# W_hh times h in a recurrent scan: six bf16 matmuls on a split h replaced by one fp32 matmul

### Which function is being tuned?

```python
def step(carry, x):                       # x = layernorm(input), h0 = cond
    h, stopped = carry
    stop = jnp.logical_or(stopped, jnp.mean(x) == 0)
    logits = jnp.concatenate([x, h]) @ W_attn.T + b_attn
    aw = jax.nn.softmax(logits)
    applied = aw @ enc
    comb = jax.nn.relu(jnp.concatenate([x, applied]) @ W_comb.T + b_comb)
    h_new = jnp.tanh(comb @ W_ih.T + b_ih + h @ W_hh.T + b_hh)
    out = h_new @ W_out.T + b_out
    ...
```

### What does the change do?

The second tanh of every pair, the split of h on VectorE and the three parts of W_hh are gone. W_hh times h is one fp32 matmul in every pair, which waits for the last tanh of its group (`h_kept`), as that still reads the PSUM tile that the matmul begins to overwrite.

```diff
         h = [sb(f"h{g}", [P, BG]) for g in range(2)]
-        h16 = [sb(f"h16{g}", [P, 2, BG], F16) for g in range(2)]
-        WP = {n: sb(n + "_parts", [P, 3, C], BF16) for n in ("WcxT", "WhhT")}
+        WP = {"WcxT": sb("WcxT_parts", [P, 3, C], BF16)}
...
-            for name in ("WcxT", "WhhT"):
+            for name in ("WcxT",):
                 part = WP[name]
...
-                if begin and end:
-                    dve.wait_ge(S(f"h_kept{a}"), ta_)
-                    tt(h16[a][:, 1], h[a][:], h16[a][:, 0], ALU.subtract).then_inc(S(f"h_split{a}"), 1)
...
-                    act.activation(h16[a][:, 0], psH[a], ACT.Tanh, bias=b_h[:])
                     act.activation(to, psH[a], ACT.Tanh, bias=b_h[:]).then_inc(S(f"h_kept{a}"), 1)
...
                 if begin:
                     if end:
-                        pe.wait_ge(S(f"h_split{a}"), ta_)
-                        for i in range(3):
-                            for k in range(2):
-                                mm(psH[a], WP["WhhT"][:, i], h16[a][:, k], start=(i + k == 0), stop=False,
-                                   skip_group_check=True)
-                    else:
-                        mm(psH[a], W["WhhT"], h[a][:], start=True, stop=False, skip_group_check=True)
+                        pe.wait_ge(S(f"h_kept{a}"), ta_)
+                    mm(psH[a], W["WhhT"], h[a][:], start=True, stop=False, skip_group_check=True)
```

### Where does the old version spend its time?

The page is one execution under the profiler, slowest core; times in us unless marked ns, Lnnn a source line. Parts: engine busy times, 40 slices in busy tenths (PEclk is TensorE's granted clock), DMA queues, the critical chain, the costliest instruction groups (busy, mean ns, idle before and its releaser), DMA issues. The chain is left out here.

```text
span 1421.1 us, 35476 instructions
## 1 busy us (share of the span) xinstructions
PE 1056.6 (74%) x11032; PEld 828.7 (58%) x11032; DVE 784.6 (55%) x2928; ACT 595.3 (42%) x1536; POOL 475.7 (33%) x964
## 2 busy tenths in 40 slices
PE   2369999999999963675766537536544699999997
PEld 2356777777777753424445325325334588888886
DVE  7453444444444366758647667667675455555554
ACT  1712333333333342535767567558554322222221
POOL 4047777761000022003953663663566100000000
PEclk9566999999999976588766665666655699999999
DMA  3000000000000011021000000000000000000001
GB/s 155 1 1 0 0 0 0 0 0 0 0 0 0 0 45 59 1 81 68 1 0 1 1 0 1 1 0 2 1 0 1 1 1 0 0 0 0 0 0 59
DMA packets 2434, 17.08 MB, mean 12 GB/s; under 512 B 848, under 2 KB 976, under 8 KB 1360
## 3 DMA queue, kind: packets, MB, share of 16 engines
q1 hardware_dynamic: 2384, 16.52, 3.0%
HBM read 14.42 MB, written 2.10 MB: 12 GB/s over the span
## 5 line engine op out<-in xcount | busy, mean ns | idle before, releaser
L1035 PE MATMUL bank<-zT_high_,weights_halves 128*128 x512 | 165.0, 403 | 11.0 <-ACTq L266 11.0
L338 ACT ACTIVATE ring<-R,nm,rs 128x128 f32<-128x128 f32 (+1 forms) x320 | 131.5, 482 | 96.2 <-POOL nm L325 80.8
L827 ACT ACTIVATE ring<-bank 128x512 f32<-128x512 f32 x128 | 76.7, 599 | 220.2 <-PE bank L1035 220.2
L1391 PE MATMUL bank<-W1B 128*8 128x129 f32 x4096 | 160.3, 284 | 0.0
L322 POOL TENSOR_SCALAR nm<-mv 128x4 f32<-128x4 f32 x104 | 32.7, 314 | 348.0 <-DVE mv L315 342.0
L347 PE MATMUL bank<-ident,ring 128*128 128x128 f32 x288 | 67.7, 380 | 103.5 <-ACT ring L338 90.9
L1341 ACT ACTIVATE h<-bank,b_h 128x32 f32<-128x32 f32 x128 | 36.9, 288 | 247.9 <-PE bank L1409 247.9
L662 DVE TENSOR_TENSOR ring<-ring,bank 128x512 f32<-128x512 f32 x128 | 88.0, 688 | 71.2 <-ACT ring L827 34.4
L347 PEld LDWEIGHTS bank<-ident,ring 128*128 128x128 f32 x288 | 48.2, 198 | 135.2 <-issue 89.2
L1028 PEld LDWEIGHTS bank<-W1B,ring 128*128 128x128 f32 x1024 | 122.9, 192 | 4.3
L1028 PE MATMUL bank<-W1B,ring 128*128 128x128 f32 x1024 | 123.3, 275 | 0.0
(11 more groups left out here) (265 smaller groups left out, 2303.5 us busy)
## 6 DMA issues: line engine op xcount, KB each, us to landing
X<-x_dram SPq DMA_DIRECT2D x1, 2048.0 KB, 7.7
R<-ctxT_dram SPq DMA_DIRECT2D x1, 2048.0 KB, 12.1
R<-ctx_tok_dram SPq DMA_DIRECT2D x1, 2048.0 KB, 7.7
R<-condb_dram SPq DMA_DIRECT2D x1, 2048.0 KB, 7.5
W1B<-wgu_dram SPq DMA_DIRECT2D x1, 2048.0 KB, 13.0
out_dram<-X SPq DMA_DIRECT2D x1, 2048.0 KB, 6.3
W1B<-wgf_dram SPq DMA_DIRECT2D x1, 1024.0 KB, 4.7
W1B<-wdn_dram SPq DMA_DIRECT2D x1, 1024.0 KB, 15.0
```

Of the source, the lines that this page charges most:

```text
L338: last = act.activation(dst[:, q * C:(q + 1) * C], one(src, j), ACT.Identity, bias=nm[w][u][:, q:q + 1], scale=rs[w][u][:, q:q + 1])
L827: act.activation(ring[f][e % 2][:], bank[f][:], ACT.Silu).then_inc(S("ffn_silu"), 1)
L1035: last = mm(ps, wgu2[w_][:, e, at:at + P], zT2[z_][:, ds(n * 512, 512)], start=(i == 0), stop=(i == 2))
L1391: last = mm(psU[g][32 * j:32 * j + 8, :], aw[g][:, j, 8 * q:8 * (q + 1)], EW1[:, g * (BG // 2) + 4 * j + q, :], start=(q == 0), stop=(q == 3))
```

### How long did it take before?

| what | us |
|---|---|
| time, median of 3 | 1421.04 |
| lowest, highest | 1419.01, 1434.17 |
| the profiled execution: its time, its span | 1422.9, 1421.1 |
| TensorE busy in the span | 1056.6 (74%) |
| VectorE busy | 784.6 (55%) |
| ScalarE busy | 595.3 (42%) |
| scan, first to last tanh (L1341) | 94.4 to 505.5 |
| granted TensorE clock, 90 to 130 us / 140 to 500 us | 0.50 / 1.00 |

### What happened to the run time?

Slower: a run takes 14.3% more time than it did.

The kernel after takes 1627.98 us (median; 1624.79 to 1628.37), the kernel before 1420.76 us in the same comparison. The ratio is 1.143, 95% interval 1.1359 to 1.1501. The forecast of 1419.5 us, 1411 to 1428, missed by some 208 us.

A forecast was written before the change was run, and what follows sets the result against it. The prediction took each scan pair to be bound by a ring of attention, VectorE reciprocal and scaling, pick matmul and later TensorE work, with W_hh outside it. The sum was 1421 - 1.5, about 1419.5 us, 1411 to 1428 for 8 in 10.

The forecast's parts named there:

- a later rise of the clock: Scan: half clock gives way later as TensorE's work changed; another hundred us there adds about 20 us, 1440 us; chance 0.05.
- 3.88 us for a half-clock pair: Early scan, until about 130 us: time of a pair of half steps at granted clock 0.50, against 3.13 at full clock.
- in the shadow of VectorE's reciprocal and scaling: Scan pair: W_hh matmuls run outside the bounding ring; after them TensorE still idles 0.32 us until VectorE delivers.
- the 0.34 us that was read from another matmul of that shape: Scan pair: the added fp32 W_hh matmul holds TensorE 0.34 us, like L1409, replacing six bf16 matmuls taking 0.15 us.
- dropping the wait for the split: Scan pair, W_hh matmul at L1423: TensorE no longer waits for the split of h, 0.25 us.
- where the forecast had 0.06: Scan pair: the loads at L1430, behind the W_hh work, come at 303.57 instead of 303.63.
- The small gain of 1 to 2 us where GpSimd works beside the scan: Early scan, some 70 pairs: without the split, about 26 delayed reciprocals gain up to 0.1 us each, 1 to 2 us.

### Why was the prediction wrong?

**The main cause.** The scan lost TensorE's full clock. The granted clock is 0.50 (1.2 GHz) through all 623 us of the scan after the change. Before it, the clock was 0.50 until 130 us and 1.00 (2.4 GHz) from 132 us to the end of the scan. A pair of half steps takes 4.85 us at half clock and 3.13 us at full clock, so some 119 pairs that had run at full clock, times 1.72 us, make about 205 us of the 207 us by which the kernel got slower. What withheld the clock was the exchange of the six bf16 matmuls for one fp32 matmul. With that alone, and the second tanh and the split kept, the kernel took 1623.49 us. With the tanh and the split gone but six bf16 matmuls in their place, it took 1425.97 us. With the six added beside the fp32 matmul, their result unread, it took 1410.46 us.

**The step that failed** is a silent assumption in the forecast's sum. That sum was the old time less 1.5 us, and it took for granted that the scan would keep the clock of the old trace. The exchange of the matmuls was priced at full clock for the whole scan, although the same trace showed that the scan starts at half clock and earns the full clock only after some 40 us. The change touches the TensorE work that earns it, and the changed scan never earned it. The forecast named a later rise of the clock as its strongest other side, but gave it too little in three ways. Its chance was 0.05. It was taken to last about a hundred microseconds, while it lasted the whole scan. And its price rested on 3.88 us for a half-clock pair, which was misread: successive tanh starts at 118.65 and 123.50 us in the old trace give 4.85 us. Priced rightly and for the whole scan, that rival is 1421 + 119 x 1.72 = 1626 us, 2 us short of the measured time.

**What held.** The forecast said that at full clock the W_hh work lies in the shadow of VectorE's reciprocal and scaling, so that one fp32 matmul fits where six bf16 ones and a wait stood. A burst of 32 unread matmuls ahead of the scan brought the changed kernel into it at full clock, and it took 1414.63 us. That is level with the kernel before (1412.08 us beside it). Its pairs took 3.13 us, and the pick matmul, which needs VectorE's result, waited 0.32 us for it, both as before. Two terms behind that were off and made up for each other, which was luck. The fp32 matmul was cheaper than assumed: the next loads began 0.14 us behind it, against the 0.34 us that was read from another matmul of that shape. And dropping the wait for the split did not give back its 0.25 us: the loads of the W_hh matmul still stood idle for 0.22 us and began 1.01 us behind the tanh of their pair, against 1.04 us before. So the loads behind the W_hh work came 0.04 us earlier, where the forecast had 0.06. The small gain of 1 to 2 us where GpSimd works beside the scan also appeared: there the old kernel took 157.2 us for 50 pairs, 3.144 us each, and the changed kernel at full clock 3.126 us over its whole scan (397.0 us for 127), so some 70 pairs gain about 1.3 us, an estimate from these two figures.

**Earning against holding.** The changed scan did not reach the full clock in 128 pairs, in any of four executions (1624.79 to 1628.37 us), but it held it for over 390 us when it was brought in at it. In the old trace TensorE stood idle from 76.6 to 83.9 us while VectorE worked, and the clock fell from 1.00 to 0.50 in that gap, at about 79 us, just ahead of the scan. It is this fall that makes it matter whether the scan itself can raise the clock. The Trainium skill, page "TensorE: Matmul & The Clock Gate", section "What's actually happening", says that the throttled clock is the default and that activity releases it. The burst run agrees: the clock went from 0.50 to 1.00 between 88 and 92 us, in the burst. TensorE's busy row doesn't tell whether the clock will rise: in the changed scan it shows 100.00 us busy of 100 at 0.50, while in the old one it showed 9.48 us of 10 just before the clock rose. The Trainium skill, page "Trainium Kernel Development and Optimization", section "Performance Expectations", warns that matmul busy time is a bad measure of how near a kernel is to its roofline, as matmuls are pipelined. The traces agree that it is a bad measure: TensorE's busy share of the span rose from 74% to 79% while the kernel got 14% slower.

**What stays open.** A second fp32 matmul in every pair left the clock at 0.50 and cost 33.5 us (1661.51 us), while six bf16 matmuls raised it. Kind and number differ together in that comparison, and the runs do not part them. Nor do they show what fixes the moment of the rise: about 131 us in the old kernel, 140 us with six bf16 matmuls and no split, and 103 us with six added. Each of these moments is from one execution, and the kernel before itself took from 1412.08 to 1434.17 us from one execution to the next, so their order may be chance.

### What carries over to other kernels?

Where a long stretch of small matmuls begins at half clock and works its way up, ask of every change to TensorE's work whether the stretch will still earn the full clock; a saving of tenths of a microsecond per pass is small beside 1.72 us per pass of lost clock. Price both levels from the old trace by the starts of one repeated instruction, and weigh them by how sure the rise is. If the stretch can hold the clock but not earn it, a short burst ahead of it is worth trying: here 8.5 us of unread matmuls took 213 us off, which won back the loss and no more.

### What was not expected of the hardware?

- More TensorE work can make a kernel faster: six unread bf16 matmuls per pair took the changed kernel from 1627.98 to 1410.46 us.
- The work of a scan that holds the full clock for over 390 us did not raise it in 614 us from the half clock.
- A full busy row doesn't show a full clock: 200.00 us busy of 200 at 0.50 with two fp32 matmuls per pair, 93.20 of 100 at 1.00 in the old kernel.
